# A graph attention kernel: direct output rows, and a new order of its start and end

## What was changed

Every batch makes its output rows directly, a tile at a time, with the transposed weights as the stationary operand (as the last batch did before); `turn_back`, `copy_oT` and `oT_sb` are gone, and the rows go to two PSUM banks by turns. The queues of all engines get a new order to suit. At the start, x of the first batch is loaded in two pieces and `a_rows` between them from another queue, blank matmuls are fewer and shorter, the root of a is found ahead of the first tile, and the second batch's scores use the rounded halves (three products a tile in place of one fp32 product). At the end, VectorE normalizes row tile 2 of the last batch in place of GpSimd, and the store of the batch before it is issued by ScalarE. Renamed semaphores and banks are left out below.

```diff
-    WARM_UP = 4
+    WARM_UP = 3
...
-        oT_ps = bank("oT_ps", [P, NT, P])
-        o_ps = bank("o_ps", [P, NT, P])
+        o_ps = [bank(f"o_ps{k}", [P, NT, P]) for k in range(2)]
...
-            load_x(0)
+            load_first_x(0)
+            sp.dma_start(a_rows[:], a_rel).then_inc(a_in, 16)
+            load_first_x(1)
+            load_first_adj(0)
             load_x(1)
-            load_first_adj(0)
             load_first_adj(1)
             load_first_adj(2)
+            load_first_adj(3)
             load_x(2)
-            load_first_adj(3)
             load_adj(1)
             load_blocks(3)
             load_x(3)
...
             for lo, hi in ((0, 2), (2, 4)):
-                sp.wait_ge(last_y_ready, hi // 2 + 1)
-                if lo == 2:
-                    sp.wait_ge(third_y_ready, 1)
+                sp.wait_ge(last_y_ready, hi)
                 sp.dma_start(out_v[LAST][:, lo:hi], y_sb[k][:, lo:hi]).then_inc(stored[k], 16)
...
             for b in range(B):
                 if b == 0:
+                    signed(1)
                     signed(2)
+                if b >= 2:
+                    variance(b - 2)
                 if b + 3 < B:
                     rooted_xT(b + 3)
+                    rest(b + 3)
                 if b >= 2:
-                    root_of_variance(b - 2)
+                    root(b - 2)
                     normal(b - 2)
                 if b + 3 < B:
-                    rest(b + 3)
                     signed(b + 3)
-            root_of_variance(LAST - 1)
+            variance(LAST - 1)
+            root(LAST - 1)
             k = (LAST - 1) % 2
             nc.gpsimd.tensor_tensor(late_shift[:], neg_mean[k][:], rstd[k][:], ALU.mult).then_inc(shift_ready, 1)
             last_root(0, 2)
             last_root(2, 4)
-            k, ky = LAST % 2, LAST % YBUF
-            pool.wait_ge(rstd_ready, LAST + 2)
-            nc.gpsimd.tensor_scalar(y_sb[ky][:, 2, :], y_sb[ky][:, 2, :], mean_var[k][:, 2, 0:1], rstd[k][:, 2:3],
-                                    ALU.subtract, ALU.mult).then_inc(third_y_ready, 1)
 
...
-                elif t == 0 and b == 1:
-                    pe.wait_ge(second_plain, 1)
                 elif t == 0:
-                    pe.wait_ge(signed_ready, b - 1)
+                    pe.wait_ge(signed_ready, b)
                 if NT * b + t >= RING and (b, t) not in ((0, 3), (1, 2)):
                     pe.wait_ge(low_ready, NT * b + t - RING + 1)
                 to = score_bank(b, t)
-                if b < 2:
-                    rows = whole[b][:, 0, t * P:(t + 1) * P]
-                    nc.tensor.matmul(to, rows, whole[b][:, 1, :], start=True, stop=True).then_inc(score_done, 1)
+                if b == 0:
+                    rows = whole[0][:, 0, t * P:(t + 1) * P]
...
-            def weigh(b):
-                pe.wait_ge(pT_ready, NT * b + NT)
-                if b >= 1:
-                    pe.wait_ge(oT_ready, b)
+            def weigh(b, t):
+                if b >= 3 and t == 0:
+                    pe.wait_ge(x_in[b % XBUF], 16 * (b // XBUF) + (0 if b % XBUF == 0 else 16))
+                pe.wait_ge(pT_ready, NT * b + t + 1)
+                if t == 0 and b == 0:
+                    pe.wait_ge(c_ready, 2)
+                elif t == 0 and b >= 2:
+                    pe.wait_ge(y_added, NT * (b - 1))
+                to = last_o(t) if b == LAST else o_ps[b % 2][:, t, :]
                 for c in range(NT):
-                    last = nc.tensor.matmul(oT_ps[:], x_sb[b % XBUF][:, c, :], pT_sb[b % 2][:, c, :, :],
-                                            start=(c == 0), stop=(c == NT - 1))
-                last.then_inc(oT_done, 1)
-
-            def turn_back(b):
-                pe.wait_ge(oT_ready, b + 1)
-                if b >= 1:
-                    pe.wait_ge(y_added, NT * b)
-                for t in range(NT):
-                    last = nc.tensor.transpose(o_ps[:, t, :], oT_sb[b % 2][:, t, :], ident[:])
-                last.then_inc(o_done, 1)
-
-            def last_weigh(t):
-                b = LAST
-                pe.wait_ge(pT_ready, NT * b + t + 1)
-                for c in range(NT):
-                    last = nc.tensor.matmul(last_o(t), pT_sb[b % 2][:, c, t, :], x_sb[b % XBUF][:, c, :],
+                    last = nc.tensor.matmul(to, pT_sb[b % 2][:, c, t, :], x_sb[b % XBUF][:, c, :],
                                             start=(c == 0), stop=(c == NT - 1))
                 last.then_inc(o_done, 1)
...
             for n in range(WARM_UP):
                 last = nc.tensor.matmul(pT_ps[1][:, 0, :], blank[:], blank[:], start=True, stop=True)
             last.then_inc(warm, 1)
+            short_blanks(1)
             pe.wait_ge(ident_ready, 1)
+            first_transpose_x(0)
             pe.wait_ge(a_in, 16)
-            nc.tensor.transpose(o_ps[:, 0, 0:R], a_rows[:], ident[0:R, 0:R]).then_inc(a_done, 1)
-            nc.tensor.matmul(pT_ps[1][:, 0, :], blank[:], blank[:], start=True, stop=True).then_inc(warm, 1)
-            first_transpose_x()
-            for n in range(2):
-                last = nc.tensor.matmul(pT_ps[1][:, 0, :], blank[:], blank[:], start=True, stop=True)
-            last.then_inc(warm, 1)
+            nc.tensor.transpose(o_ps[0][:, 0, 0:R], a_rows[:], ident[0:R, 0:R]).then_inc(a_done, 1)
+            short_blanks(2)
+            first_transpose_x(1)
+            short_blanks(2)
             score(0, 0)
             pe.wait_ge(c_step, 3)
-            nc.tensor.transpose(o_ps[:, 1, 0:R], c_wide[:], ident[0:R, 0:R]).then_inc(c_done, 1)
+            nc.tensor.transpose(o_ps[0][:, 1, 0:R], c_wide[:], ident[0:R, 0:R]).then_inc(c_done, 1)
+            score(0, 1)
             transpose_x(1)
-            score(0, 1)
             score(0, 2)
             score(0, 3)
-            for b in range(LAST):
+            transpose_p(0, 0)
+            score(1, 0)
+            transpose_x(2)
+            transpose_p(0, 1)
+            score(1, 1)
+            transpose_p(0, 2)
+            weigh(0, 0)
+            transpose_p(0, 3)
+            score(1, 2)
+            score(1, 3)
+            weigh(0, 1)
+            weigh(0, 2)
+            weigh(0, 3)
+            for b in range(1, LAST):
                 transpose_p(b, 0)
                 score(b + 1, 0)
-                if b == 0:
-                    transpose_x(2)
-                else:
-                    turn_back(b - 1)
                 transpose_p(b, 1)
                 score(b + 1, 1)
                 transpose_p(b, 2)
-                if b == 0:
-                    score(1, 2)
+                weigh(b, 0)
                 transpose_p(b, 3)
-                if b >= 1:
-                    score(b + 1, 2)
+                score(b + 1, 2)
                 score(b + 1, 3)
-                weigh(b)
+                weigh(b, 1)
+                weigh(b, 2)
+                weigh(b, 3)
             transpose_p(LAST, 0)
             transpose_p(LAST, 1)
-            turn_back(LAST - 1)
-            last_weigh(0)
+            weigh(LAST, 0)
             transpose_p(LAST, 2)
-            last_weigh(1)
+            weigh(LAST, 1)
             transpose_p(LAST, 3)
-            last_weigh(2)
-            last_weigh(3)
+            weigh(LAST, 2)
+            weigh(LAST, 3)
...
             act.dma_start(w_rows[:], time_w[None, :].broadcast_to((R, T))).then_inc(w_in, 16)
-            act.dma_start(a_rows[:], a_rel).then_inc(a_in, 16)
             act.dma_start(t_rows[:], t_rel).then_inc(t_in, 16)
...
                     act.wait_ge(root_ready, 1)
                     nc.scalar.mul(halves[k][:, 0, :].rearrange("d (t p) -> d t p", t=NT), xT_ps[:],
                                   root_a[:]).then_inc(high_ready, 1)
                 else:
                     act.wait_ge(turned, b - 2)
-                    if b >= 5:
+                    if b >= 4:
                         act.wait_ge(score_done, NT * (b - 3) + NT)
                     nc.scalar.mul(halves[k][:, 0, :], xT_sb[b % 2][:], root_a[:]).then_inc(high_ready, 1)
...
-            def copy_oT(b):
-                act.wait_ge(oT_done, b + 1)
-                if b >= 2:
-                    act.wait_ge(o_done, b - 1)
-                nc.scalar.copy(oT_sb[b % 2][:], oT_ps[:]).then_inc(oT_ready, 1)
 
...
             act.wait_ge(ones_ready, 2)
             nc.scalar.activation(table[:, 0:1], ones_col[:], ACT.Sin).then_inc(table_ready, 1)
+            whole_half(0)
             cosines()
-            whole_half()
+            whole_half(1)
             nc.scalar.activation(table[:, 1:2], ones_col[:], ACT.Exp).then_inc(table_ready, 1)
...
-            copy_pT(1, 0)
-            lift(2, 0)
             copy_pT(1, 1)
             high(3)
+            lift(2, 0)
             copy_pT(1, 2)
...
             for b in range(2, LAST):
                 copy_pT(b, 0)
                 exponents(b, 3)
                 copy_pT(b, 1)
                 lift(b + 1, 0)
                 copy_pT(b, 2)
```

(163 more changed lines are left out.)

62 lines of the change are left out of this document (12 added, 50 removed).

## The computation

```python
def _L0_gnn_ref(hidden, adj, A_interval, a_rel, t_rel, time_w):   # A_interval is adj too
    e_struct = jnp.einsum('bid,bjd,rd->bijr', hidden, hidden, a_rel)
    tenc = jax.lax.stop_gradient(jnp.cos(A_interval[..., None] * time_w))
    e_time = jnp.einsum('bijt,rt->bijr', tenc, t_rel)
    e = jax.nn.leaky_relu(e_struct + e_time, negative_slope=LRELU_SLOPE)
    idx = jnp.clip(adj - 1, 0, 4)[..., None]
    sel = jnp.take_along_axis(e, idx, axis=-1)[..., 0]
    alpha = jnp.where((adj >= 1) & (adj <= 5), sel, NEG)
    alpha = jax.nn.softmax(alpha, axis=-1)
    return jnp.einsum('bij,bjd->bid', alpha, hidden)
x = _layernorm(x + _L0_gnn_ref(x, adj, adj, a_rel, t_rel, time_w), axis=-1)
```

## The kernel as it stood

| | before |
|---|---|
| median of 3 runs | 154.59 us (154.58 to 155.76) |
| the profiled execution, its time / its span | 154.33 us / 152.5 us |
| granted TensorE clock, mean | 0.994 |
| TensorE busy | 144.2 us, 95% of the span |
| ScalarE busy | 138.4 us, 91% |
| VectorE busy | 132.4 us, 87% |
| GpSimd busy | 91.9 us, 60% |
| DMA, the 16 engines' share | 72.0% in the main queue, 28.58 MB |
| chain of waits, share of TensorE | 86% |
| ScalarE's copies of `oT_ps` (L657) | 15 of 572 ns |

### One profiled run, no edit

One profiled execution on the slowest core, in us unless ns is written; L12 is line 12 of the kernel. 1 busy time (PEld: TensorE's weight loads), 2 busy tenths in 40 slices (PEclk: granted clock), 3 DMA queues, 4 the chain that ended last, 5 costly groups with the idle time before them and its releaser, 6 DMA issues.

```text
span 152.5 us, 2880 instructions
## 1 busy us (share of the span) xinstructions
PE 144.2 (95%) x682; PEld 97.4 (64%) x682; DVE 132.4 (87%) x458; ACT 138.4 (91%) x297; POOL 91.9 (60%) x156
## 2 busy tenths in 40 slices
PE   5998999999999999999999999999999999999960
PEld 4745557485766758485857667584857667584950
DVE  5479799979999999989999999989999999899691
ACT  3679999999999999999999999999999999999750
POOL 2100062924959597795949596885949498577073
PEclk9999999999999999999999999999999999999997
DMA  5999999999698949597988959494970102202205
GB/s 137 260 368 157 302 203 269 357 363 258 187 264 289 245 148 285 111 336 106 338 132 279 207 186 265 142 301 101 346 110 21 48 0 73 69 0 71 69 0 148
DMA packets 52913, 28.79 MB, mean 189 GB/s; under 512 B 28313, under 2 KB 44702, under 8 KB 52894
## 3 DMA queue, kind: packets, MB, share of 16 engines
q1 hardware_dynamic: 52864, 28.58, 72.0%
q10 hardware_dynamic: 30, 0.01, 0.0%
HBM read 24.38 MB, written 4.19 MB: 187 GB/s over the span
## 4 chain that ended last, share of the span: by engine, by line
PE 86%; DVE 4%; ACT 3%; DMA 2%; issue 1%; POOL 1%; ACTq 0%
PE oT_ps L498 34%; PE pT_ps L490 17%; PE ring L481 9%; PE ring L482 8%; PE ring L483 8%; PE o_ps L507 4%; PE ring L477 3%; DMA a_rows<-in_L_gnn_a_rel_dram 2%; ACT p_sb L643 1%; DVE y_sb L913 1%; ACT near_sb L636 1%; DVE y_sb L886 1%; PE xT_ps L459 1%; ACT pT_sb L651 1%; POOL y_sb L426 1%
## 5 line engine op out<-in xcount | busy, mean ns | idle before, releaser
L498 PE MATMUL oT_ps<-pT_sb,x_sb 128*128 128x512 f32 x120 | 54.0, 593 | 0.0
L643 ACT ACTIVATE p_sb<-e_sb,low_all 128x512 f32<-128x512 f32 x64 | 46.9, 736 | 0.4 <-DVE low_all L856 0.3
L845 DVE SCALAR_TENSOR_TENSOR near_sb<-adj_sb,ring 128x512 f32<-128x512 int32 x56 | 37.7, 678 | 9.5 <-issue 6.1
L856 DVE CUSTOM_DVE_ANT_0 e_sb<-ring,near_sb 128x512 f32<-128x512 f32 x63 | 42.6, 679 | 0.2
L651 ACT COPY pT_sb<-pT_ps 128x512 f32<-128x512 f32 x64 | 36.1, 591 | 3.1 <-PE pT_ps L490 2.5
L490 PEld LDWEIGHTS pT_ps<-ident,p_sb 128*128 128x128 f32 x256 | 30.3, 141 | 13.0 <-issue 7.9
L636 ACT ACTIVATE ring<-ring,c_lift 128x512 f32<-128x512 f32 x56 | 37.3, 674 | 0.3 <-DVE near_sb L845 0.3
L498 PEld LDWEIGHTS oT_ps<-pT_sb,x_sb 128*128 128x128 f32 x120 | 22.6, 189 | 23.5 <-issue 21.6
L490 PE MATMUL pT_ps<-ident,p_sb 128*128 128x128 f32 x256 | 36.2, 273 | 1.0 <-ACT p_sb L643 0.8
L481 PE MATMUL ring<-halves 128*128 128x512 f32 x56 | 26.7, 478 | 0.0
L399 POOL TENSOR_SCALAR y_sb<-y_sb,neg_mean,rstd 128x128 f32<-128x128 f32 x56 | 24.3, 446 | 1.6
(11 more groups left out here) (109 smaller groups left out, 142.7 us busy)
## 6 DMA issues: line engine op xcount, KB each, us to landing
adj_sb<-in_adj_dram SPq DMA_DIRECT2D x15, 1024.0 KB, 5.7
x_sb<-in_x_dram SPq DMA_DIRECT2D x16, 256.0 KB, 5.4
out_dram<-y_sb SPq DMA_DIRECT2D x15, 256.0 KB, 3.2
x_blk<-in_x_dram SPq DMA_DIRECT2D x52, 64.0 KB, 5.4
adj_sb<-in_adj_dram SPq DMA_DIRECT2D x4, 256.0 KB, 5.8
out_dram<-y_sb SPq DMA_DIRECT2D x2, 128.0 KB, 2.1
w_rows<-in_L_gnn_time_w_dram ACTq DMA_DIRECT2D x1, 1.2 KB
a_rows<-in_L_gnn_a_rel_dram ACTq DMA_DIRECT2D x1, 2.5 KB
```

Source lines behind the costliest of these rows:

```text
L498: last = nc.tensor.matmul(oT_ps[:], x_sb[b % XBUF][:, c, :], pT_sb[b % 2][:, c, :, :], start=(c == 0), stop=(c == NT - 1))
L643: nc.scalar.activation(p_sb[k][:, t, :, :].rearrange("p c q -> p (c q)"), e_sb[k][:, t, :], ACT.Exp, bias=low_all[:, at:at + 1], scale=-1. ...
L845: nc.vector.scalar_tensor_tensor(near, adj_sb[b % ADJBUF][:, t, :], -1.0, term, ALU.add, ALU.add).then_inc(adj_added, 1)
L856: nc.vector.tensor_tensor_reduce(out=e_sb[k][:, t, :], in0=score_bank(b, t), in1=near_sb[at % NEARBUF][:], scale=-SLOPE * BIG, scalar=3.0e ...
```

## A guess before measuring

The prediction took TensorE, busy for all of the 8.49 us period, to bound the middle. Its terms summed as 154.6 - 3.8 (periods) + 0.7 (waits) - 0.4 (start) - 0.8 (end) = 150.3 us, between 148.6 and 152.8.

## Measured

Change in run time: -3.5%.

The kernel takes 149.72 us (149.19 to 149.83), where the kernel before took 154.86 us beside it: a ratio of 0.965, with a 95% interval of 0.960 to 0.970. It is faster by 3.5%. The profiled execution took 149.83 us, its span is 148.0 us. Two executions of a later experiment, the one with wide blanks, were slow, at 151.27 and 153.50 us with a mean granted clock of 0.982 and 0.973; every other execution here had 0.989 or more.

The account below looks back on a forecast made before the run.

Parts of the forecast that it names:

- Its mechanism for the middle: Middle: TensorE bounds, so what the change takes off it there comes off the time if ScalarE and VectorE keep up.
- the start: Start: a new queue for a_rows, less blank work and no late root bring 0.4 us net.
- the end: End: a turning back off TensorE's queue and shorter work on VectorE than on GpSimd, together 0.8 us.
- The period's term: Middle: 0.44 us saved less 0.17 for the direct product; period falls 0.27 to 8.22 us, 3.8 us over 14.
- ScalarE kept up: Middle: ScalarE loses its 0.57 us copy of the transposed output and stands at about 7.8 us of 8.22.
- The waits that were to come back: Middle: VectorE at 95% of the new period brings back waits of about 0.05 us a period, 0.7 us in all.
- the chain for the second batch's rounded halves: Start: the second batch's scores wait for a root, a rest and signed halves by three engines in turn; no separate size.
- less blank work: Start: one of three sources of the 0.4 us net gain, with no size of its own.
- The first of these: End: another turning back of 0.44 us leaves TensorE's queue.
- The second: End: GpSimd's 0.87 us for a row tile gives way to shorter work on VectorE, about 0.4 us.

## Review

### Why the prediction was right in its total and wrong in several of its terms

The prediction was 150.3 us, between 148.6 and 152.8; measured were 149.72. Its mechanism for the middle was right. Its terms were off: it gave the middle 3.1 us (3.8 by shorter periods, less 0.7 for waits) where the profiles show 4.76, the start 0.4 us where it cost 0.83, and the end 0.8 where it gave 0.57. That the total came out as near as it did is luck: the misses offset each other.

- **The main cause** is TensorE's shorter queue in the middle. TensorE is busy for all of a batch's period, 8.49 us before and 8.09 after, and over 14 periods the middle became 4.8 us shorter, while start and end together became 0.3 us longer and the span became 4.5 us shorter. With four idle transposes a batch put back into TensorE's queue and nothing else, the period was 8.52 us and the kernel took 154.79 us, against 154.74 us of the kernel before beside it.
- **The period's term was mis-sized.** The prediction took turning the output back (0.44 us) less a dearer direct product (0.17 us), 0.27 us a period. The product cost 0.14 more, and it left out a wait of about 0.09 us in most periods: in the old order TensorE came to the fourth tile's score 3.83 us after it had begun the first tile's, and waited for VectorE to free the bank that the two share. Now it comes there after 4.30 us, since a tile's product of 0.89 us stands ahead, and VectorE frees the bank 0.43 us sooner; either would do. The period fell by 0.40 us, 5.6 us over 14 in place of 3.8. The row was there to read before: in the chain the first record of the fourth tile's score took 0.32 us where the others took 0.23 or 0.24. Three longer periods of the kernel before, 0.65 us over in all, went too, and no term stood for them.
- **ScalarE kept up**, as predicted, but barely. With a copy of the old size put back in its queue alone, the period was 8.22 us, ScalarE had no gap left, and the kernel took 153.06 us. So only the removal of both, TensorE's transposes and ScalarE's copy, gives the 0.40.
- **The waits that were to come back** were put at 0.05 us in every period, 0.7 us in all, because VectorE stood at 95% of the period. They came as one: 1.42 us at 41 us. The change put VectorE's transpose of the x blocks (64 KB loads of x for later scores) at the front of its period, and there it comes for batch 6 at 39.35 us, while the blocks land at 41.17; in the old kernel they landed at 39.86 and VectorE came to them at 43.96. With that one transpose at its old place there was no wait for blocks that landed at 42.82 us, and 0.28 us was lost one period later. The kernel took 149.44 us, no clear gain over the changed one.
- **The start** was to give 0.4 us and cost 0.83. The prediction counted the earlier load of a and less blank work, and held the chain for the second batch's rounded halves for the danger. That chain cost nothing that could be seen: with plain scores for the second batch its first transposes of weights came at 23.42 us, against 23.17 us with the halves in an execution with the same late rise of TensorE's rate. What failed is the step "less blank work": the blanks bring TensorE to its rate. With 64 columns in place of 128 the first two score tiles ran at half the rate, 2.05 and 1.94 us for a pair of records in place of 1.10 and 1.12, and the second batch began at 22.28 us; with the blanks wide again it began at 20.43. All five traces with narrow blanks have this half rate in both tiles, none of the three with wide ones has it in the second. The granted clock in the profile shows 1.00 in both, so this is read from the records' lengths alone. The Trainium skill (TensorE: Matmul & The Clock Gate, "Part 1: The HAM clock gate") says that the array has two rates, 1.2 and 2.4 GHz, and gets the higher one by activity; the pairs of 2.05 and 1.02 us agree with two rates.
- **What the start gains or loses doesn't reach the end whole.** The late blocks meet whatever comes earlier: with wide blanks the second batch began 1.85 us earlier and the span was 1.0 us shorter, the wait having grown from 1.85 to 2.68 us. The other way round, with plain scores for the second batch the middle began 1.14 us later than in the changed kernel, the wait was gone, and the span was 0.3 us shorter. With wide blanks and the blocks also loaded ahead of the adjacency of that batch the kernel took 147.89 us, and the following blocks were late in turn. The Trainium skill (DMA: Bandwidth & Descriptors, "Queues, rings and completion order") says that a DMA engine takes the descriptors of one ring in their order; the landing at 38.7 us in place of 40.15, when the blocks were issued ahead, agrees. The 250 to 415 GB/s in the slices from 28 to 37 us, against a mean of 195 over the span, show how loaded the queues were.
- **The end** was to give 0.4 us by the turning back that leaves and 0.4 by the row tile moved to VectorE, and gave 0.57 in all. The first of these failed: from the last batch's first transposes to its first product 1.32 us pass, and before the change 1.34 us. Where the turning back stood, TensorE now stands idle 0.29 us until ScalarE has copied the first transposed tile. The second came nearly as expected: GpSimd's 0.87 us and the 0.10 ahead of it became 0.60 and 0.03 us on VectorE, 0.34 less. The remaining 0.2 us lie behind the last normalized rows, and no run takes them apart.

### What to carry to other kernels

When one engine is busy for a whole period, price each entry of its queue by start to start, and look in the chain for records of the same kind that are longer than their siblings: that is a hidden wait that a new order can cover (0.32 us beside 0.23 here). Before work is called useless filler, check what it holds up; here blank matmuls of half the width took nearly the same time and left the array slow for two tiles. And before an engine's entry is moved forward, compare when its load lands with when the entry will now come: a stall there swallows what the stages ahead of it have won, and hides what they have lost.

### What the runs showed of the hardware

- Narrower blank matmuls saved next to nothing: from four blank records' beginning to the next entry's, 0.91 us passed with 64 columns (profile of the changed kernel) and 0.93 and 1.01 us with 128 (the two kernels with wide blanks).
- The rise of TensorE's rate came at about 10.1 us in the profile of the changed kernel and at about 12 us in two others with the same blanks, while both kernels with wide blanks had the full rate from the first tile or within it, and the kernel before within it. The second batch's beginning moved with it, 22.28 against 23.17 us. All of these stretches show a granted clock of 1.00.
- ScalarE's 128x512 copy of 0.57 us took 0.47 us of a full queue. Busy time summed from such records is more than the queue holds.
